# Decoder on one core: the Linear experts' f32 products as sums of three products of f16 pairs, 512 columns at a time

### What does this kernel compute?

```
gate_scores = einsum('bsd,de->bse', x, Wg) + bg            # 8 experts, top 2
masked = where(top2(gate_scores), gate_scores, -inf)
w = softmax(masked)
out = einsum('bse,bseh->bsh', w, einsum('bsd,edh->bseh', x, We) + be)

h_new = tanh(x_t @ Wi.T + bi + h @ Wh.T + bh)              # layer 1, 1024 steps
```

### What was edited?

The experts' weights and the normalised input are each kept as a high and a low f16 part (weights times 64), and a product is x_hi w_hi + x_hi w_lo + x_lo w_hi, added up in one bank over 512 columns, that is, two experts at a time. The gates are formed in the same way. The 2 MB of expert weights come in two loads of 1 MB through `qs`, the queries' buffer of cross-attention, after the first `self_load_max`; ScalarE writes their high parts and VectorE the low ones, a quarter of a load at a time, and the second load waits for the split of the first. Cross-attention's ones (`x_one` 1 and 2) are written into `qs` behind the split. VectorE also writes the low part of each tile of x. The factor 64 is taken out in the exponent of the gates and in one more routing step. Several semaphores are joined into one with a count (`filled`, `filled_v`, `prepared`, `ctx_in`), which is left out below.

```diff
@@ LinearExperts
-    STEPS = 13
+    STEPS = 14
+    PER = 3 * KD
...
-        st.add("pe", "lin_gates", self.gates, 2 * NH, 0.2, lambda j: rank(j // TC) + 0.1,
+        st.add("pe", "lin_gates", self.gates, 2 * NH, 0.4, lambda j: rank(j // TC) + 0.1,
...
-        st.add("pe", "lin_make", self.make, 2 * NH * E0 * KD, 0.43, lambda i: rank(i // (E0 * KD * TC)) + 0.2,
-               opens=lambda i: ("lin", i // (2 * KD)) if i % (2 * KD) == 0 else None,
-               behind=[("lin_turn", lambda i: i // (E0 * KD * TC) + 1), ("lin_bias", lambda i: i // (E0 * KD))])
+        per = self.PER * E0 // 2
+        st.add("pe", "lin_make", self.make, 2 * NH * per, 0.216, lambda i: rank(i // (per * TC)) + 0.2,
+               opens=lambda i: ("lin", i // self.PER) if i % self.PER == 0 else None,
+               behind=[("lin_turn", lambda i: i // (per * TC) + 1), ("lin_bias", lambda i: i // per)])
...
@@ gates
-        acc(pe, o[:, at:at + E0], [(self.xT[:, k, column(j):column(j) + P], self.w.wg[:, k, :]) for k in range(KD)]
-            ).then_inc(self.s["gates"], 1)
+        acc(pe, o[:, at:at + E0],
+            [(x[:, k, p:p + P], wt[:, k, :])
+             for x, wt in ((self.xh, self.w.wg_hi), (self.xh, self.w.wg_lo), (self.xl, self.w.wg_hi))
+             for k in range(KD)]).then_inc(self.s["gates"], 1)
@@ route_step
         if step == 11:
+            return v.tensor_scalar(top, top, LIFT, None, ALU.mult)
+        if step == 12:
             return v.reciprocal(top, top)
@@ exp
-        act.activation(self.gate[:], self.gate[:], ACT.Exp).then_inc(self.s["gexp"], 1)
+        act.activation(self.gate[:], self.gate[:], ACT.Exp, scale=1 / LIFT).then_inc(self.s["gexp"], 1)
@@ make
-        last = pe.matmul(o[:, D * (e % 2):D * (e % 2) + D], self.xT[:, k, column(j):column(j) + P],
-                         self.w.we[:, k, D * e:D * e + D], start=k == 0, stop=k == KD - 1)
-        if e % 2 and k == KD - 1:
+        part, k = at // KD, at % KD
+        x, wt = ((self.xh, 0), (self.xh, 1), (self.xl, 0))[part]
+        last = pe.matmul(o[:], x[:, k, column(j):column(j) + P], self.w.we[:, wt, k, D * e:D * e + 2 * D],
+                         start=at == 0, stop=at == self.PER - 1)
+        if at == self.PER - 1:
             last.then_inc(self.s["made"], 1)
@@ CrossAttention
-        st.add("v", name + "_one", self.one, 4, lambda i: (0.5, 1.2, 1.2, 0.5)[i], lambda i: early(i // 3), behind=first)
+        st.add("v", name + "_one", self.one, 4, lambda i: (0.5, 1.2, 1.2, 0.5)[i], lambda i: early(i // 3), behind=first + weights)
...
+            if i == 1:
+                v.wait_ge(*self.queries_free)
@@ all_layers
-        xT2, xT4, xT3 = sb("xT2", [P, KD, CW]), sb("xT4", [P, KD, CW]), g.xT3
+        xT2, xT4, xT3 = sb("xT2", [P, KD, CW]), sb("xT4", [P, 2, KD, CW], F16), g.xT3
...
-                for k in range(KD):
-                    sp.dma_start(we.we[:, k, :].rearrange("p (e o) -> p e o", e=E0),
-                                 a["L0_ffn_We"][:, k * P:(k + 1) * P, :].rearrange("e p o -> p e o")
-                                 ).then_inc(s["experts_in"], 16)
+        def load_experts(sp, k):
+            if k:
+                sp.wait_ge(s["we_split"], 4)
+            sp.dma_start(we_whole.rearrange("p (e o) -> p e o", e=E0),
+                         a["L0_ffn_We"][:, k * P:(k + 1) * P, :].rearrange("e p o -> p e o")).then_inc(s["we_in"], 16)
...
+        def we_high(act, i):
+            act.wait_ge(s["we_in"], 16 * (i // 4 + 1))
+            act.activation(we.we[:, 0, i // 4, we_part(i)], we_whole[:, we_part(i)], ACT.Copy, scale=LIFT
+                           ).then_inc(s["we_high"], 1)
+
+        def we_low(v, i):
+            v.wait_ge(s["we_high"], i + 1)
+            v.scalar_tensor_tensor(out=we.we[:, 1, i // 4, we_part(i)], in0=we_whole[:, we_part(i)], scalar=LIFT,
+                                   in1=we.we[:, 0, i // 4, we_part(i)], op0=ALU.mult, op1=ALU.subtract
+                                   ).then_inc(s["we_split"], 1)
...
-            act.activation(xT4[:, :, column(i):column(i) + P], ln4.bank(i), ACT.Copy).then_inc(ln4.s["stored"], 1)
+            act.activation(xT4[:, 0, :, column(i):column(i) + P], ln4.bank(i), ACT.Copy).then_inc(s["n4_high"], 1)
+
+        def store4_low(v, i):
+            v.wait_ge(s["n4_high"], i + 1)
+            at = column(i)
+            v.tensor_tensor(xT4[:, 1, :, at:at + P], ln4.bank(i), xT4[:, 0, :, at:at + P], ALU.subtract
+                            ).then_inc(ln4.s["stored"], 1)
...
+        st.add("v", "n4_low", store4_low, 2 * NH, 0.43, tile_rank(0, 40.8), closes=lambda i: ("n4", i))
+        st.add("sp", "load_experts", load_experts, KD, 2.0, lambda k: 10.3, after=8.0,
+               behind=[("load", lambda k: 5), ("self_load_max", lambda k: 1)])
+        st.add("act", "we_high", we_high, 4 * KD, 0.65, lambda i: 45.0)
+        st.add("v", "we_low", we_low, 4 * KD, 0.68, lambda i: 45.0)
+        st.add("v", "lift_gates", lift_gates, 4, 0.2, lambda i: 10.3)
```

More of the change, by code:

```diff
@@ L507, in start @@
         pe.wait_ge(self.norm.s["stored"], 2)
-        pe.wait_ge(self.w.s["lifted"], 1)
-        pe.wait_ge(self.w.s["b_in"], 1)
-        pe.wait_ge(self.w.s["row_in"], 1)
+        pe.wait_ge(self.w.s["prepared"], 2)
+        pe.wait_ge(self.w.s["filled"], 1)
         for parity, m, k in self.pieces:
@@ L521, in hi @@
         if t == 1:
-            pe.wait_ge(self.w.s["w_lo"], 1)
+            pe.wait_ge(self.w.s["prepared"], 3)
         if t - 2 in self.clear_at:
@@ L868, in keep_v @@
         act.wait_ge(self.s["vmade"], j + 1)
-        act.wait_ge(self.w.s["va_ones"], 2)
+        act.wait_ge(self.w.s["filled_v"], 2)
         act.activation(self.va[:, tile_of(j)[3], 0:H * VW].rearrange("p (h w) -> p h w", w=VW)[:, :, 0:DH],
@@ L875, in load_q @@
         self.proj.wait_kept(sp, c, (0, 1))
-        sp.wait_ge(self.w.s["qs_zeros"], 2)
+        sp.wait_ge(self.w.s["filled"], 5)
         sp.wait_ge(*self.w.zeros_in)
@@ L892, in load_k @@
         self.proj.wait_kept(sp, c, (2, 3))
-        sp.wait_ge(self.w.s["ks_ones"], B * (c + 1))
+        sp.wait_ge(self.w.s["filled"], 5 + B * (c + 1))
         if c:
@@ L1010, with __init__ @@
 class CrossAttention:
-    def __init__(self, st, name, layers, chunks, xT, scr, rank, room, first, later):
+    def __init__(self, st, name, layers, chunks, xT, scr, rank, room, first, weights, later):
         self.st, self.g, self.name, self.layers, self.chunks = st, st.g, name, layers, chunks
@@ L1121, in rows_k @@
         sp.wait_ge(self.s["zeroed"], layer + 1)
-        sp.wait_ge(*w.rows_in)
+        for sem, count in w.rows_in:
+            sp.wait_ge(sem, count)
         rows = self.s[f"k_rows{layer}"]
@@ L1263 @@
 class LinearExperts:
-    STEPS = 13
+    STEPS = 14
+    PER = 3 * KD
     def __init__(self, st, w, ln, xT, rank):
-        self.st, self.g, self.w, self.ln, self.xT = st, st.g, w, ln, xT
+        self.st, self.g, self.w, self.ln, self.xh, self.xl = st, st.g, w, ln, xT[:, 0], xT[:, 1]
         sb = st.sb
@@ L1284, in __init__ @@
         st.add("act", "lin_keep", self.keep, NK, 0.5, r(0.14), closes=lambda c: ("lin_w", c))
-        st.add("pe", "lin_make", self.make, 2 * NH * E0 * KD, 0.43, lambda i: rank(i // (E0 * KD * TC)) + 0.2,
-               opens=lambda i: ("lin", i // (2 * KD)) if i % (2 * KD) == 0 else None,
-               behind=[("lin_turn", lambda i: i // (E0 * KD * TC) + 1), ("lin_bias", lambda i: i // (E0 * KD))])
+        per = self.PER * E0 // 2
+        st.add("pe", "lin_make", self.make, 2 * NH * per, 0.216, lambda i: rank(i // (per * TC)) + 0.2,
+               opens=lambda i: ("lin", i // self.PER) if i % self.PER == 0 else None,
+               behind=[("lin_turn", lambda i: i // (per * TC) + 1), ("lin_bias", lambda i: i // per)])
         st.add("pe", "lin_bias", self.bias, 2 * NH, 0.43, lambda j: rank(j // TC) + 0.21, opens=lambda j: ("lin_b", j),
-               behind=[("lin_make", lambda j: E0 * KD * j)])
+               behind=[("lin_make", lambda j: per * j)])
         st.add("v", "lin_mix", self.mix, 2 * NH * (E0 + 1), 0.48, lambda i: rank(i // ((E0 + 1) * TC)) + 0.22,
@@ L1302, in gates @@
             o = self.st.take(pe, "lin_gates", j // TC)
-        pe.wait_ge(*self.w.experts_in)
+        pe.wait_ge(self.w.s["wg_split"], 2)
         pe.wait_ge(self.ln.s["stored"], j + 1)
-        at = E0 * (column(j) // P)
-        acc(pe, o[:, at:at + E0], [(self.xT[:, k, column(j):column(j) + P], self.w.wg[:, k, :]) for k in range(KD)]
-            ).then_inc(self.s["gates"], 1)
+        at, p = E0 * (column(j) // P), column(j)
+        acc(pe, o[:, at:at + E0],
+            [(x[:, k, p:p + P], wt[:, k, :])
+             for x, wt in ((self.xh, self.w.wg_hi), (self.xh, self.w.wg_lo), (self.xl, self.w.wg_hi))
+             for k in range(KD)]).then_inc(self.s["gates"], 1)
     def route(self, v, i):
@@ L1312, in route @@
             v.wait_ge(self.s["gates"], TC * (c + 1))
-            v.wait_ge(*self.w.experts_in)
```

(100 more changed lines are left out.)

### Where does the old version spend its time?

The page is one execution under the profiler, slowest core; times in us unless marked ns, Lnnn a source line. Parts: engine busy times, 40 slices in busy tenths (PEclk is TensorE's granted clock), DMA queues, the critical chain, the costliest instruction groups (busy, mean ns, idle before and its releaser), DMA issues.

```text
span 1467.7 us, 48130 instructions
## 1 busy us (share of the span) xinstructions
PE 1420.8 (97%) x19734; PEld 1006.2 (69%) x19734; DVE 806.5 (55%) x2574; ACT 594.2 (40%) x2778; POOL 38.0 (3%) x60
## 2 busy tenths in 40 slices
PE   5699899999999999999999999999999999999998
PEld 4466367777777777776776777777767677766555
DVE  6636864287854126967572225766444653455473
ACT  2052223734314784342248874551342334332310
POOL 1000000000000000000000000000000000000000
PEclk9799999999999999999999999999999999999999
DMA  5734100110000002110000002310000100002000
GB/s 160 143 79 107 38 2 2 23 41 3 2 2 3 2 4 43 35 25 3 2 3 3 3 3 90 94 25 1 2 2 15 39 3 2 16 2 38 16 1 15
DMA packets 45468, 40.17 MB, mean 27 GB/s; under 512 B 9723, under 2 KB 44486, under 8 KB 45254
## 3 DMA queue, kind: packets, MB, share of 16 engines
q1 hardware_dynamic: 43526, 36.32, 10.5%
q10 hardware_dynamic: 1728, 0.79, 0.5%
HBM read 25.81 MB, written 10.80 MB: 25 GB/s over the span
## 4 chain that ended last, share of the span: by engine, by line
PE 92%; DVE 4%; DMA 2%; SPq 1%; issue 0%; ACT 0%; DVEq 0%; ACTq 0%
PE b L516 22%; PE b L1596 9%; PE b L1376 9%; PE b L535 7%; PE b L1648 7%; PE b L1004 6%; PE b L975 5%; PE b L741 4%; PE b L920 4%; PE b L697 3%; DVE mx L929 3%; PE b L1257 2%; PE b L1232 2%; PE b L652 2%; PE b L1193 1%; PE b L459 1%
## 5 line engine op out<-in xcount | busy, mean ns | idle before, releaser
L516 PEld LDWEIGHTS b<-hp,whp 128*128 128x128 f16 x12276 | 482.2, 96 | 255.9 <-ACT hp L561 147.7
L516 PE MATMUL b<-hp,whp 128*128 128x2 f16 x12276 | 538.3, 165 | 1.8 <-ACT hp L561 0.5
L567 DVE TENSOR_TENSOR hp<-hist,hp 128x4 f16<-128x4 f32 x1023 | 165.5, 162 | 449.4 <-ACT hist L562 439.6
L561 ACT ACTIVATE hp<-b 128x4 f16<-128x4 f32 x1024 | 177.9, 174 | 511.5 <-PE b L516 499.2
L929 DVE TENSOR_REDUCE mx<-b 128x1 f32<-128x512 f32 (+3 forms) x304 | 188.3, 653 | 2.5 <-PE b L923 1.5
L989 ACT ACTIVATE vp<-b 128x512 f32<-128x512 f32 x288 | 170.8, 601 | 21.3 <-PE b L978 13.2
L562 ACT ACTIVATE hist<-b 128x4 f32<-128x4 f32 x1024 | 177.2, 173 | 0.0
L1596 PE MATMUL b<-vp,heads 128*128 128x512 f16 x576 | 159.9, 378 | 0.0
L535 PE MATMUL b<-whp 128*128 128x512 f16 (+7 forms) x562 | 149.8, 339 | 0.0
L1376 PE MATMUL b<-we,xT 128*128 128x256 f32 x512 | 147.7, 405 | 0.0
L920 PE MATMUL b<-heads 128*128 128x512 f16 (+3 forms) x384 | 112.6, 331 | 5.9 <-DVE mx L929 2.4
(11 more groups left out here) (203 smaller groups left out, 1573.4 us busy)
## 6 DMA issues: line engine op xcount, KB each, us to landing
x_qs<-qx_scr SPq DMA_DIRECT2D x48, 128.0 KB
qx_scr<-xq_pair SPq DMA_DIRECT2D x16, 256.0 KB, 2.1
heads<-q_scr SPq DMA_DIRECT2D x24, 128.0 KB, 4.4
heads<-k_scr SPq DMA_DIRECT2D x36, 64.0 KB, 2.6
x<-in_x SPq DMA_DIRECT2D x8, 256.0 KB, 6.4
q_scr<-tail SPq DMA_DIRECT2D x8, 256.0 KB, 2.3
k_scr<-tail SPq DMA_DIRECT2D x8, 256.0 KB, 2.3
we<-in_L_ffn_We SPq DMA_DIRECT2D x2, 1024.0 KB
```

The costliest lines, as they stand in the source:

```text
L516: return pe.matmul(self.z(t)[:, m], self.w.whp[:, a, k, m * P:(m + 1) * P], self.g.hp16[:, (t - 1) % 2, part, k, :], start=False, stop=Tru ...
L561: act.activation(self.g.hp16[:, t % 2, 0], self.z(t), ACT.Tanh, scale=1 / LIFT).then_inc(self.s["hi_ready"], 1)
```

### How fast was the old version?

| | before |
|---|---|
| median of three runs | 1479.22 us (1477.72 to 1484.81) |
| the profiled execution's own time | 1469.44 us |
| its span | 1467.7 us |
| TensorE busy | 1420.8 us (97%), weight loads 1006.2 us (69%) |
| VectorE busy | 806.5 us (55%) |
| ScalarE busy | 594.2 us (40%) |
| share of the chain that ended last | TensorE 92%, VectorE 4%, DMA 2% |
| L1376, experts' products | 512 products, 147.7 us busy, 9% of the chain |
| L535, filler products | 562 products, 149.8 us busy, 7% of the chain |
| L1400, VectorE's mixing | 128 operations, 483 ns each |

### What was expected?

TensorE was taken to bound the kernel where the change acts: 27.6 us saved, 3 us added on the path, some 4 of the remaining 24 lost to new order and filler, so 1479 - 20 = 1459 us, range 1446 to 1471.

### What happened to the run time?

Faster: a run takes 2.8% less time than it did.

| | before | after |
|---|---|---|
| median of six runs | 1478.84 us (1477.30 to 1484.81) | 1438.47 us (1429.52 to 1446.88) |
| ratio of the times | | 0.9717, 95% interval 0.9674 to 0.9759 |
| the profiled execution's own time, span | 1469.44, 1467.7 us | 1442.69, 1440.9 us |
| mean granted clock of the profiled execution | 0.987 | 0.974 |

A forecast was written before the change was run, and what follows sets the result against it.

The forecast's parts named there:

- TensorE bounds the kernel, and 24 products for 32 a tile save 27.6 us of it: Experts' tiles on TensorE: 5.18 us instead of 6.91 each, 27.6 us over sixteen tiles, little of it off the path.
- An f16 product of 512 columns takes the same: Experts' products on TensorE: an f16 product of 512 columns takes 0.216 us, as an f32 one of 256 does.
- The expert weights load later: Loads through the queries' buffer may hold up chunk 0's cross-attention; with growing steps, about 1484 us; no separate chance given.
- 3 us on the path for what was added: VectorE's sixteen low halves (about 7 us), 5 us of weight splitting, one more routing step a chunk: 3 us on the path.
- 4 us lost to a new order and filler: Scheduling on TensorE: of the remaining 24 us saved, some 4 are lost to a new order and filler products.
- The smaller pieces: Between recurrence steps: smaller products let the scheduler pack more, steps grow; part of the way to about 1484 us.

### Why was the prediction right in direction and too small?

The prediction said 20 us faster, 1459 us; measured were 40 us, 1438.5 us, below its range of 1446 to 1471. At equal clock (means moved to a granted clock of 0.980, at 10.1 us for each 0.01) the gain is 43.0 us. The main cause is that the Linear experts' work on TensorE became cheaper in two ways, of which the prediction counted one: fewer products, worth 24.0 us, and f32 products that cost more between the recurrence's short ones than in a row, some 13 us. TensorE bounds the kernel (busy 97% of the span before, 96% after), so nearly all of both came through to the end. From each expert product to the next start on TensorE the sum was 124.2 us before, 111.9 with as many f16 products as there were f32 ones, and 85.3 after the change.

**TensorE bounds the kernel, and 24 products for 32 a tile save 27.6 us of it: right.** Giving the products back, with a fourth f16 term that makes them 32 a tile again, cost 24.0 us at equal clock. The trace agrees from its side: of the sum above, 26.6 us (111.9 to 85.3) are those products.

**"An f16 product of 512 columns takes the same" as an f32 one of 256: the step that failed.** The price of the removed products, 0.216 us each, was read from tiles in chunks 0 and 3 where f32 products follow one another, and used for all four chunks. Chunks 1 and 2, the end of chunk 0 and parts of chunk 3 run between the recurrence's products of two columns, and the trace of the kernel before reads otherwise there: an f32 product behind a short one takes 462 ns and not 379, and its successor starts after 0.299 us and not 0.216. This holds for 61 of the 64 calls in each of chunks 1 and 2, and for 20 and 16 in chunks 0 and 3. At 0.083 us each these 158 are 13.1 us, which f16 products do not pay (0.215 us in the same place). With four f16 products where the kernel before has two f32 calls, two to each operation of the planner and with the same 34 recurrence steps, the experts' chunk 1 took 40.3 us and not 45.4: 5.1 us, 61 times 0.083. The whole of that kernel was 1460.5 us at equal clock against 1478.3, with the other parts of the change in it. The 13.0 us by which chunk 1 shrank from before to after are then 6.9 us of fewer products, 5.1 us of this, and three recurrence steps fewer.

What sticks out is the weight load: 190 ns in f32, 96 in f16, with only 25 ns of product in front of it to hide behind. In the same trace an f32 product of 128 columns behind a short one loses 0.084 us where its weights load for 188 ns, and 0.035 where they load for 140; and the 0.083 us of a product of 256 columns shrink to 0.042 behind a product of 154 columns, and to nothing behind an f32 one of 128. No run changed the load alone, so this rests on the traces. The Trainium skill, page "TensorE: Matmul & The Clock Gate", section "Weight-path perf modes", says that the fast weight load is used for 128 weights whose type is not FP32. The 96 ns here in f16 and 190 in f32 agree with that, though the trace does not show the mode itself.

**The expert weights load later, which the prediction named as the way to a slower kernel, 1484 us: it helped.** The kernel before with the two loads moved to after the first load of self-attention's maxima, and nothing else changed, had its recurrence start 2.9 us earlier and was 2.8 us (+-1.0) faster at equal clock (by the plain ratio, 0.9996 with an interval of 0.9965 to 1.0027, it can't be told from before). Two loads of 1 MB at 40 us had held the DMA queue's issuing for 9 us (4.71 for themselves, 4.27 for the load behind them) in front of the weights of layer 1's cross-attention keys, whose products come ahead of self-attention's first pass in TensorE's order; that pass' first maximum came at 61.1 us before and at 58.9 after the change. In the changed kernel the split of the weights was done by 106 us, and cross-attention's first maxima came at 151.5 us against 153.4 before, so nothing waited for it.

**3 us on the path for what was added (low halves, weight splitting, a longer routing): not seen.** The kernel with the fourth term has all of these and as many products as before, and is 19.0 us faster than before at equal clock. Taking off the 13.1 and the 2.8, 3.1 us of gain are left over and no cost shows. What makes up these 3.1 us stays open, 0.9 of them being the gates' products, whose time fell from 7.0 to 6.1 us.

**4 us lost to a new order and filler: about right in size.** The products gave 24.0 of 27.6 us, and filler products rose from 562 to 586; that the missing 3.6 us went into filler is not shown. The smaller pieces, which the prediction feared would let steps grow, did neither good nor harm that shows: with two products to an operation of the planner, three terms took 1436.8 us against 1435.3, and four terms 1460.5 against 1459.3, all at equal clock and with errors of 0.5 to 1.6. In the experts' chunk 1 a step took 1.05 us after the change and 1.34 before.

The sum at equal clock: 24.0 + 13.1 + 2.8 + 3.1 left open = 43.0 us. The 24.0 and the 2.8 are differences between kernels; the 13.1 is counted in the trace. The sums of start times give 12.3 for it (124.2 to 111.9), as some f16 products of chunk 0 started at half clock.

**The clock was no term of the prediction.** The median clock of the changed kernel's six runs is 0.978, that of 23 runs before 0.981, worth about 3 us; with so few runs and clocks from 0.969 to 0.987 it is not shown that the change lowers the clock. The two profiled executions lie 0.013 apart, which alone makes the pair look 13 us worse: when the experts' chunk 3 ends the changed kernel is 39.9 us ahead (1010.5 us against 1050.4), at the end of the span 26.8. The kernel after, windows in which the clock had fallen (all engines, then clock):

```profile
1073.00:1084.00 11.00, 11.00 (x93) 6.83 (x93) 3.19 (x13) 1.61 (x11) 0.81 (x2) 0.54 0.00 0
...
1264.00:1278.00 14.00, 14.00 (x161) 8.83 (x161) 4.58 (x19) 3.56 (x25) 0.48 (x1) 0.51 0.01 2
```

The kernel before in the same windows:

```profile
1073.00:1084.00 11.00, 11.00 (x181) 7.46 (x180) 4.70 (x18) 5.32 (x26) 0.00 (x0) 1.00 0.01 1
...
1264.00:1278.00 14.00, 14.00 (x214) 10.82 (x213) 6.13 (x27) 4.54 (x31) 0.69 (x1) 1.00 0.12 40
```

TensorE shows as busy all through in either, yet 93 products fit into 11 us mostly at half clock where the kernel before, at another place in its work, did 181. In the 20 us ahead of 1073 TensorE was busy for all 20.00 us. The falls behind 1000 us lie at 1073, 1117 and 1264 us in the changed kernel's profile, at 1286 and 1300 us in that of the kernel with the fourth term, and none but the end's is in that of the kernel before. But with the expert load moved the kernel before has them too, at 1066, 1120 and 1308 us, so they do not come with the f16 products. Their cause was not looked for.

### What carries over to other kernels?

Take the price of a product from the place where it runs, not from a run of its own kind: between short products an f32 product cost 0.299 us here, in a row 0.216. Where f32 products are woven between short ones, f16 parts save what sticks out as well as the columns; the f32 products of the gated experts' down projection still show the same 0.299 us behind the recurrence's products, 65 times in the profile after. Before two profiles or two medians are compared, put their granted clocks side by side: 0.01 of clock was 10 us here, more than the 3 us of the moved load, or the 1 us by which larger pieces for the planner differed.

### What was not expected of the hardware?

- An f32 product of 256 columns behind products of two columns lasts 462 ns instead of 379, with an f32 weight load of 187 ns begun 23 ns ahead of it; an f16 product of 512 columns in the same place lasts 377 ns with a load of 95 ns begun 23 ns ahead. An f32 product of 128 columns there loses 0.084 us with a load of 188 ns and 0.035 with one of 140.
- A small load behind two of 1 MB waited in the issuing itself: a load of 115.5 KB took 4.27 us to issue behind them and 0.34 us without them.
- Behind 1000 us stretches of half clock of 3 to 24 us appear with TensorE busy all through, at other places in the profile of each kernel that has them (busy 10.00 of 10 us from 1066 in the kernel before with the expert load moved, 24.00 of 24 us from 1283 in the kernel with the fourth term and two products to an operation), and the runs of one kernel spread by 17 us (1429.5 us at a clock of 0.983, 1446.9 at 0.969).
